# Reordering work at the borders of a two-layer decoder: clears, taps, released banks and last rows

### What is the reference?

```python
x = _layernorm(x + _L0_attn_ref(x, ...))
x = _layernorm(x + _L0_xattn_ref(x, ctx_4096, ctx_4096))
x = _layernorm(x + _L0_ffn_ref(x, ...))
x = _layernorm(x + _L1_attn_ref(x, ...))                     # the state space
x = _layernorm(x + _L1_xattn_ref(x, ctx_4096, ctx_4096, ...)) # the second attention
x = _layernorm(x + _L1_ffn_ref(x, ...))                      # the routed layer

# opening of the state space
gate, xBC, dt = jnp.split(hidden_states @ in_proj_w.T, [INTER, INTER + CONV_DIM], axis=-1)
xBC = silu(causal_conv(xBC, conv_w, 4 taps) + conv_b)
x, Bm, Cm = jnp.split(xBC, [INTER, INTER + NG * SS], axis=-1)
dt = jnp.clip(jax.nn.softplus(dt + dt_bias), DT_MIN, DT_MAX)
cs = jnp.cumsum(dt * A)                    # A = -(1 .. 128), one value a head
seg = cs[..., :, None] - cs[..., None, :]  # exp(seg), lower triangle, weighs C B^T

# routed layer
base = xf @ W_base.T + b_base
rw, sel = jax.lax.top_k(xf @ W_router.T, 2)
rw = jax.nn.softmax(rw, axis=-1)
lora = jnp.einsum('ter,te,eor->to', jnp.einsum('td,erd->ter', xf, A), w, B) * SCALING
out = base + lora
```

### Which lines change?

Four places change. In both attentions VectorE runs `skip` where the next pair would enter rather than where it would project, that is ahead of the norm's factors. In the opening of the state space GpSimd splits the first weights first and clears and selects when the dt chain has reached `DT_LINK`; ScalarE takes silus, parts and the first chunk's two taps in another order. In the routed layer ScalarE makes the high part of the first row ahead of the high parts of `w` and `b`, and VectorE takes the factors of the last two rows in slot 3 rather than slot 1. At its end VectorE leaves the gather of row 6 until after the low part of the last row and makes an `offset` of -mean * rstd for the six early rows, which ScalarE then normalizes; the early rows are stored in pairs on ScalarE's signal, and the last two one by one.

```diff
--- before.py
+++ after.py
@@ -520,7 +520,7 @@
                     dve.wait_ge(probs_ready, PAIRS * NU + 2)
                     dve.sem_inc(ring_s.freed, SKIPPED)
 
-                run(dve, enter, project, attend, last_project=skip)
+                run(dve, enter, project, attend, last_enter=skip)
 
             @block.tensor
             def _(pe):
@@ -1170,7 +1170,21 @@
             @block.gpsimd
             def _(pool):
                 nc.gpsimd.iota(rate_i, pattern=[[-1, NH]], base=-1, channel_multiplier=0).then_inc(rate_made, 1)
-                pool.wait_ge(normed, B)
+
+                def low(dst, src, high_part, done):
+                    nc.gpsimd.tensor_tensor(dst, src, high_part.bitcast(F32), ALU.subtract).then_inc(done, 1)
+
+                def split_bc(turn):
+                    for m in range(2):
+                        pool.wait_ge(bc_hi, nth(turn, 2, m))
+                        carry(pool)
+                        low(ygl[m][:, :, :], raw_bc[:, :, m * P:(m + 1) * P], ygh[m][:, :, :], bc_lo)
+
+                split_bc(0)
+                for n in range(2):
+                    pool.wait_ge(wi_hi, n + 1)
+                    low(wil[n][:, :, :], raw_in[n][:, :, :], wih[n][:, :, :], wi_lo)
+                pool.wait_ge(dt_chain, DT_LINK)
                 carry(pool)
                 nc.gpsimd.memset(diff_s[:, :], 1.0).then_inc(diff_made, 1)
                 nc.gpsimd.memset(diff_l[:, :, :], 0.0).then_inc(diff_made, 1)
@@ -1183,20 +1197,6 @@
                                             pattern=[[-1, B], [0, P]], channel_multiplier=1).then_inc(diff_made, 1)
                 pool.wait_ge(diff_made, 3 + 2 * PARTS)
                 pool.sem_inc(summed, 2)
-
-                def low(dst, src, high_part, done):
-                    nc.gpsimd.tensor_tensor(dst, src, high_part.bitcast(F32), ALU.subtract).then_inc(done, 1)
-
-                def split_bc(turn):
-                    for m in range(2):
-                        pool.wait_ge(bc_hi, nth(turn, 2, m))
-                        carry(pool)
-                        low(ygl[m][:, :, :], raw_bc[:, :, m * P:(m + 1) * P], ygh[m][:, :, :], bc_lo)
-
-                split_bc(0)
-                for n in range(2):
-                    pool.wait_ge(wi_hi, n + 1)
-                    low(wil[n][:, :, :], raw_in[n][:, :, :], wih[n][:, :, :], wi_lo)
 
                 def step(g, k, ch, n, i):
                     pool.wait_ge(wo_hi, n * 2 + 2)
@@ -1258,8 +1258,6 @@
 
                 def project(n, i, use0, gate_free):
 
-                    for half in range(2):
-                        tap(first_place(use0 + half), half, col(n, C_TAP + 3), col(n, C_BIAS))
                     for half in range(2):
                         silu(first_place(use0 + half), xs[:, i, half], half, xs_ready)
                     for half in range(2):
@@ -1322,11 +1320,14 @@
                 bc_silu(first_place(1), 1)
                 act.wait_ge(bc_ready, 2)
                 bc_half(0, first_place(3), 3)
+                bc_silu(first_place(2), 2)
                 piece(1)
+                act.wait_ge(bc_ready, 3)
+                tap(first_place(4), 0, col(0, C_TAP + 3), col(0, C_BIAS))
                 piece(2)
-                for u in (2, 3):
-                    bc_silu(first_place(u), u)
+                bc_silu(first_place(3), 3)
                 act.wait_ge(bc_ready, 4)
+                tap(first_place(5), 1, col(0, C_TAP + 3), col(0, C_BIAS))
                 project(0, 0, 4, 1)
 
                 def step(g, k, ch, n, i):
@@ -2228,6 +2229,7 @@
         applied, biased, x_hi, hw_hi = (sem(n) for n in ("applied", "biased", "x_hi", "hw_hi"))
         gap_ready, odds_ready, routed, hw_ready, chain = (sem(n) for n in ("gap", "odds", "routed", "hw", "chain"))
         normed, stored = sem("normed"), sem("stored")
+        offset = sb("offset", [P, EARLY])
 
         ring_x = Banks(tiles("x", 2), sem("x_filled"), sem("x_freed"))
         ring_h = Banks(tiles("h", 1), sem("h_filled"), sem("h_freed"))
@@ -2239,10 +2241,14 @@
 
             @block.sync
             def _(sp):
-                for b in range(0, B, 2):
-                    sp.wait_ge(normed, b + 2)
-                    sp.dma_start(out[b:b + 2, :, :].rearrange("b t d -> t b d"), res[:, b:b + 2, :]).then_inc(stored, 16)
-                sp.wait_ge(stored, 16 * (B // 2))
+                for first in range(0, EARLY, 2):
+                    sp.wait_ge(x_hi, B + first + 2)
+                    sp.dma_start(out[first:first + 2, :, :].rearrange("b t d -> t b d"), res[:, first:first + 2, :])\
+                        .then_inc(stored, 16)
+                for b in range(EARLY, B):
+                    sp.wait_ge(normed, b - EARLY + 1)
+                    sp.dma_start(out[b, :, :], norm.row(b)).then_inc(stored, 16)
+                sp.wait_ge(stored, 16 * (EARLY // 2 + B - EARLY))
 
             @block.gpsimd
             def _(pool):
@@ -2261,9 +2267,12 @@
             def _(act):
                 raw.wait(act)
                 nc.scalar.activation(ah[:, :, :], raw["a"][:, :, :], ACT.Copy).then_inc(w_hi, 1)
-                nc.scalar.activation(wh[:, :, :], raw["w"][:, :, :], ACT.Copy).then_inc(w_hi, 1)
-                nc.scalar.activation(bh[:, :], raw["b"][:, :], ACT.Copy, scale=SCALING).then_inc(w_hi, 1)
                 act.sem_inc(ring_h.freed, 1)
+
+                def high(s, j):
+                    bank = ring_x.to_read(act, s, j)
+                    nc.scalar.activation(xh[j][:, :, :], bank[:, :].rearrange("p (k n) -> p k n", k=KT),
+                                         ACT.Copy).then_inc(x_hi, 1)
 
                 def slot(s, j):
                     if live(s, 1):
@@ -2273,14 +2282,19 @@
                         bank = ring_t.to_read(act, s - 2)
                         nc.scalar.activation(hh[:, j], bank[:, 0:P], ACT.Copy).then_inc(hw_hi, 1)
                     if live(s, 0):
-                        bank = ring_x.to_read(act, s, j)
-                        nc.scalar.activation(xh[j][:, :, :], bank[:, :].rearrange("p (k n) -> p k n", k=KT),
-                                             ACT.Copy).then_inc(x_hi, 1)
+                        high(s, j)
+                    if is_first(s):
+                        nc.scalar.activation(wh[:, :, :], raw["w"][:, :, :], ACT.Copy).then_inc(w_hi, 1)
+                        nc.scalar.activation(bh[:, :], raw["b"][:, :], ACT.Copy, scale=SCALING).then_inc(w_hi, 1)
                     if live(s, 1):
                         act.wait_ge(gap_ready, s)
                         nc.scalar.activation(odds[:, :], gap[:, :], ACT.Exp).then_inc(odds_ready, 1)
 
                 run_slots(act, slot, DEPTH)
+                act.wait_ge(chain, LINKS * B + 1)
+                for b in range(EARLY):
+                    nc.scalar.activation(norm.row(b), norm.row(b), ACT.Identity, scale=norm.rstd[:, b:b + 1],
+                                         bias=offset[:, b:b + 1]).then_inc(x_hi, 1)
 
             @block.vector
             def _(dve):
@@ -2304,6 +2318,7 @@
 
                 def slot(s, j):
                     b, i = s - 1, 1 - j
+                    last = isinstance(s, int) and s == B + 1
                     link = Chain(dve, chain, LINKS, b)
                     if live(s, 2):
                         dve.wait_ge(biased, s - 1)
@@ -2311,6 +2326,7 @@
                         norm.apply(xs[:, j], s).then_inc(applied, 1)
                     if is_first(b):
                         split_rest()
+                    if is_first(b - 2 if isinstance(b, int) else b):
                         norm.factors(dve, EARLY)
                     if live(s, 3):
                         bank = ring_f.to_read(dve, s - 3, i)
@@ -2328,7 +2344,7 @@
                         carry(dve)
                         link(nc.vector.max_index(top_at[:, :], top[:, :], logits))
                         link(nc.vector.tensor_copy(chosen[:, :], top_at[:, 0:TOP]), wait=False)
-                    if live(s, 3):
+                    if live(s, 3) and not last:
                         ring_f.wait_taken(dve, s - 3)
                         norm.gather(dve, s - 3)
                     if live(s, 0):
@@ -2357,10 +2373,14 @@
                                                 h[:, i, 0:ER].rearrange("p (e r) -> p e r", e=E1),
                                                 route[:, :].unsqueeze(2).to_broadcast([P, E1, R1]), ALU.mult)\
                             .then_inc(hw_ready, 1)
-                    if isinstance(s, int) and s == B + 1:
+                    if last:
+                        ring_f.wait_taken(dve, s - 3)
+                        norm.gather(dve, s - 3)
                         norm.factors(dve, 0, EARLY)
-                        for b in range(EARLY):
-                            norm.apply(norm.row(b), b).then_inc(normed, 1)
+                        early = slice(0, EARLY)
+                        nc.vector.scalar_tensor_tensor(out=offset[:, :], in0=norm.mv[:, early, 0], scalar=-1.0,
```

(2 more changed lines are left out.)

### What did one profiled run look like?

The page is one execution under the profiler, slowest core; times in us unless marked ns, Lnnn a source line. Parts: engine busy times, 40 slices in busy tenths (PEclk is TensorE's granted clock), DMA queues, the critical chain, the costliest instruction groups (busy, mean ns, idle before and its releaser), DMA issues. The chain is left out here.

```text
span 2245.7 us, 43174 instructions
## 1 busy us (share of the span) xinstructions
PE 2105.3 (94%) x14464; PEld 1649.0 (73%) x14464; DVE 1611.6 (72%) x2383; ACT 1185.5 (53%) x1723; POOL 931.4 (41%) x675
## 2 busy tenths in 40 slices
PE   7998787999999999999999999999999879999977
PEld 5666676778778877877878877877877665775656
DVE  5656866885786687588588488488578558668677
ACT  4444415773674575476376376277366236566541
POOL 0111022782583485386188178178258201011021
PEclk9999988999999999999999999999999889999988
DMA  3000202110011011011011011011010020010000
GB/s 132 10 19 1 62 1 80 54 58 24 32 55 38 29 58 38 15 57 53 14 44 67 0 58 60 8 44 57 14 42 28 0 99 2 11 44 2 1 1 38
DMA packets 39445, 81.35 MB, mean 36 GB/s; under 512 B 8712, under 2 KB 10376, under 8 KB 39368
## 3 DMA queue, kind: packets, MB, share of 16 engines
q1 hardware_dynamic: 39288, 80.01, 10.5%
q0 software_dynamic: 80, 0.26, 0.1%
HBM read 77.37 MB, written 2.88 MB: 36 GB/s over the span
## 5 line engine op out<-in xcount | busy, mean ns | idle before, releaser
L1402 DVE SCALAR_TENSOR_TENSOR m_conv<-m_x,m_par,m_conv 128x508 f32<-128x508 f32 (+2 forms) x384 | 283.8, 739 | 25.7 <-ACT m_conv L1245 3.7
L1480 DVE TENSOR_TENSOR m_decay<-m_decay,m_cb 128x1024 f32<-128x1024 f32 x128 | 223.1, 1743 | 69.8 <-ACT m_decay L1346 69.8
L1216 POOL TENSOR_TENSOR m_yg<-m_yg,m_gate 128x512 f32 (+1 forms) x126 | 217.8, 1728 | 127.5 <-ACT m_gate L1358 106.3
L226 PE MATMUL m_x<-m_x_high,m_wih 128*128 128x512 f32 x512 | 220.2, 430 | 0.6 <-DVE m_conv L1402 0.6
L1346 ACT ACTIVATE m_decay<-m_decay 128x1024 f32<-128x1024 f32 x128 | 136.0, 1062 | 144.4 <-DVE m_decay L1489 144.4
L1517 DVE TENSOR_TENSOR m_ygl<-m_yg,m_ygh 128x512 fp32r<-128x512 f32 x128 | 88.6, 692 | 171.0 <-ACT m_ygh L1238 170.1
L1238 ACT ACTIVATE m_ygh<-m_yg 128x512 fp32r<-128x512 f32 x128 | 80.5, 630 | 239.7 <-PE m_y L226 233.1
L1188 POOL TENSOR_TENSOR m_wil<-m_raw_in,m_wih 128x1024 fp32r<-128x1024 f32 x64 | 206.9, 3234 | 0.0
L226 PE MATMUL m_y<-m_woh,m_ygh 128*128 128x512 f32 x512 | 202.7, 396 | 2.2 <-DVE m_ygl L1517 1.4
L226 PE MATMUL m_x<-m_x_high,m_wil 128*128 128x512 f32 x512 | 201.0, 393 | 0.0
L226 PE MATMUL m_y<-m_wol,m_ygh 128*128 128x512 f32 x512 | 200.3, 391 | 0.0
(11 more groups left out here) (378 smaller groups left out, 5219.8 us busy)
## 6 DMA issues: line engine op xcount, KB each, us to landing
m_raw_in<-in_w_chunks SPq DMA_DIRECT2D x64, 512.0 KB, 3.3
m_raw_out<-in_w_out SPq DMA_DIRECT2D x64, 256.0 KB, 3.4
a_raw<-in_w_attn SPq DMA_DIRECT2D x4, 1024.0 KB, 9.9
m_raw_bc<-in_w_bc SPq DMA_DIRECT2D x8, 512.0 KB, 4.1
a_xin<-in_x SPq DMA_DIRECT2D x4, 512.0 KB, 3.8
res<-in_x SPq DMA_DIRECT2D x1, 2048.0 KB, 17.6
l_cin<-in_ctx SPq DMA_DIRECT2D x8, 256.0 KB, 2.7
m_diff_s<-cs_parts SPq DMA_DIRECT2D x128, 6.0 KB
```

The source lines that it names most:

```text
L226: ins = nc.tensor.matmul(out, a, b, start=first and k == 0 and m == 0, stop=last and k == n - 1 and m == 2)
L1216: nc.gpsimd.tensor_tensor(y, y, gate[:, i, half], ALU.mult).then_inc(gated, 1)
L1402: ins = nc.vector.scalar_tensor_tensor(out=acc[:, :, d:], in0=bank[:, :, :P - d], scalar=taps(TAPS - 1 - d), in1=acc[:, :, d:], op0=ALU.mu ...
L1480: nc.vector.tensor_tensor(decay[:, half], decay[:, half], cb[:, 4 * half:4 * half + 4, :].rearrange("p b l -> p (b l)").unsqueeze(1) .to_b ...
```

### What were the times without the change?

| | us |
|---|---|
| median of 3 runs | 2250.6 (2250.32 to 2251.27) |
| profiled execution, its own time | 2247.48 |
| its span in the trace | 2245.7 |

### What happened to the run time?

Run time stayed within half a per cent, down by 0.26%.

| | before | after |
|---|---|---|
| median of 15 runs each, us | 2250.3 (2245.8 to 2251.3) | 2244.2 (2240.1 to 2249.4) |
| ratio | | 0.9974, 95% interval 0.9966 to 0.9983 |
| profiled execution, its own time, us | 2247.5 | 2248.0 |
| its span in the trace, us | 2245.7 | 2246.3 |

The change makes the kernel 0.26% faster, about 5.9 us by the ratio. The forecast was 10.5 us; the median lies just above the forecast range. The executions of the changed kernel spread over 9 us, and the profiled one lies 3.8 us above the median, so its span can't be set against the span before as a whole. It is read by stages.

What follows compares the result with a forecast made beforehand. TensorE was taken to set the pace of the long middle, so only borders where it waits could gain. The terms -6.5 - 3.0 + 1.2 - 2.2 = -10.5 gave 2240.1 us, range 2236.5 to 2244.0.

Steps and rivals of the forecast that it cites:

- The second attention, forecast -6.5 us: End of the second attention: releasing the skipped banks before the norm factors ends TensorE's 6.56 us wait, minus 6.5 us.
- The first attention, forecast nothing: Output products of the first attention: they had no such wait for the release, so no gain.
- The factors of the two late rows, forecast +1.2 us: Routed layer, slot 3: some 3 us of factors fall where VectorE has about 1 us to spare, plus 1.2 us.
- The end, forecast -3.0 us: Kernel's end: six early rows (2.83 us) leave VectorE for ScalarE, 3.6 us in parallel; last store half as large: minus 3.0.
- The weight copies behind the first x copy, forecast nothing: Moving the weight copies behind the first x copy gains nothing, since the weight split still ends near the same time.
- The opening of the state space, forecast -2.2 us: State space's opening: TensorE gains its 1.96 us wait, dt chain about 1.5, taps free 2.7 on VectorE; counted minus 2.2.
- The way to slower, that GpSimd's clears and selects stretch VectorE: State space's opening: 9.6 us of GpSimd beside dt chain and convolutions adds some 15 us, ending near 2255; slower 0.03.

### Why was the prediction wrong?

The forecast was a gain of 10.5 us to 2240.1 us, with a range up to 2244.0; measured were 2244.2 us, a gain of 5.9 us (2.9 in a second measurement, whose median was 2247.9 us). The gain comes from one line, and the routed layer gave part of it back. That is the main cause, and each half of it was run alone: with the early release of the skipped banks in the second attention alone the kernel took 2243.0 us against 2250.3, ratio 0.9973; with the routed layer's changes alone it took 2253.7 us, ratio 1.0014. The direction was right for the reason given, the largest term. That the median came so near to the range is luck, as single executions of the changed kernel lie between 2240.1 and 2249.4 us.

- **The second attention, forecast -6.5 us: right.** TensorE had waited 6.56 us for VectorE's release, which stood behind the norm factors. With the release moved ahead of them, the first output ran at once, the second waited for GpSimd's split, and the last addition came at 2169.04 in the trace of that line alone (forecast 2168.9). The border shortened by 6.5 us there, and by 4.9 us in the profiled execution of the whole change, where the clock fell to half behind the wait of 1.78 us and the second output took 4.21 us instead of 2.66. The forecast counted those products at the full clock only; of the five traces with the early release two show 2.66 us and three 4.21.
- **The first attention, forecast nothing: right.** Its first output had no wait before and has none after. Its second output, behind the same wait of 1.82 us, took 2.65, 3.70, 2.63 and 3.82 us in four traces without the early release there, and 4.21, 3.61, 2.64 and 4.20 us in four with it, so it is the clock and not the change.
- **The factors of the two late rows, forecast +1.2 us: the step that failed.** It was sized by VectorE's spare time in slot 3, and loosely at that: some 3 us of factors less about 1 us to spare would have been 2, and no row showed the 1 us. What was missed is that the factors stand ahead of the addition of the first row, and that this addition frees the output bank for the third row. TensorE waited 2.83 us for it in all three traces that have the factors there, and the clock then fell: the next 15 output products took 5.30 us where the same products had taken 3.75 before. With the factors back in slot 1 the wait is gone and the routed layer takes 65.99 us instead of 70.35, so the term was 4.4 us and not 1.2; with them in slot 3 but behind the addition, TensorE waits 1.6 us for a later low part, near the forecast's term, and the layer takes 69.2. The factors were also longer than in slot 1, 3.9 us instead of 2.9, because their second step took 1.25 us instead of 0.17 beside a GpSimd addition.
- **The end, forecast -3.0 us: too large.** Measured from the last output product, 12.62 us instead of 13.78, that is -1.2. VectorE's part was shorter by 2.1 us: the last row's addition starts 3.12 us after the last product instead of 5.20. But ScalarE needed 4.33 us for the six rows (3.6 had been counted), and its first pair is stored from 2238.47 on, just 3.3 us ahead of the last rows, so that the last stores queue behind the pairs: the transfers run without a break from 2239.4 to 2244.9, at 375 GB/s in the mean, where before they had stood still between the early rows and the last. From the start of the last normalization to the end it took 5.1 us instead of 4.2. The half-sized store saved nothing. ScalarE's part and the new order of the stores weren't run apart.
- **The gather moved behind the last low part, not counted:** TensorE's wait for that low part ahead of the last output products shrank from 1.66 to 0.86 us.
- **The weight copies behind the first x copy, forecast nothing: right.** The first output product started 8.60 us into the layer, 8.66 before.
- **The opening of the state space, forecast -2.2 us: it hung on the clock.** Alone it measured a ratio of 0.9994 (0.9985 to 1.0003). The reasons held: the wait of 1.96 us went, the 3.29 us step took 1.23 without its GpSimd neighbour, the taps cut VectorE's wait ahead of the first chunk's convolutions from 3.13 us to 0.50, and the next group's weights came too late to use all of it (ScalarE waited 1.24 us for them). The 1.23 us that the forecast read beside the 3.29 belongs to another operation, but a later step of the same form took 1.23 us too. What was missed is that TensorE, being early, then waits 1.48 us for the dt chain and 1.24 us for the first convolution. In three traces the clock was at half behind these waits, the next 12 products took 5.3 us instead of 2.9, and the state space took 1470.7 to 1471.0 us (1470.2 before); in two it was at full, and the state space took 1467.1 and 1467.4 us. In those two the clock was up earlier as well: its mean in the stretch of 10 us with the dt projection was 0.93 and 0.97, and 0.60 to 0.62 in the other three. What decides between the two in one execution isn't shown.
- **The way to slower, that GpSimd's clears and selects stretch VectorE: did not come.** The convolutions beside them took 2.30 us for three steps, as before; the selects themselves took 8.30 us instead of 7.22. All of that lies in the first select, which took 2.17 us instead of 1.08 beside a VectorE product of two SBUF inputs; the product kept its 1.22 us. The Trainium skill, GPSIMD Engine Reference, section Specifications, says that GpSimd shares its SBUF interfaces with VectorE, and that contention arises with VectorE instructions in a two-port mode or with two SBUF inputs. The traces agree for two inputs: the stretched step (3.29 against 1.23 us) and the product beside the first select have two SBUF inputs, the convolutions have one and the other in PSUM. A step with one SBUF input was stretched too, 1.87 against 0.69 us; no run shows which mode it was in.

Added up from rows of the profiled execution: -4.9 for the second attention's border, +2.2 for the routed layer with its end, +0.8 for the state space and -0.8 for the unchanged part of the second attention, and +3.3 ahead of the state space (1.6 of it the first attention's second output, 0.7 already there before that attention's end, 1.0 in unchanged code between), which is the +0.6 of the spans. The parts measured alone, by their ratios, give 0.27% + 0.06% - 0.14% = 0.19% of gain, beside 0.26 and 0.13% for the whole.

### What carries over to other kernels?

A release that stands behind unrelated work on the releasing engine is worth looking for first: here the row that showed it, 6.56 us, was a wait of TensorE whose releaser was an engine's queue and not an operation. Before work is moved into a slot, ask not only whether the engine has time there but which operation behind it frees a buffer; that operation goes first. And count a new wait on TensorE twice, once as idle time and once for the products behind it that may run at half the clock.

### What did the runs show of the hardware that was not expected?

The granted clock falls to 0.50, that is to 1.2 from 2.4 GHz, after waits of TensorE of only 1 to 3 us, and not each time. Behind the waits of 1.8 us between the two outputs of an attention, twelve products of 512 columns took, from the first start to the last, 2.6 to 2.7 us in some executions and 3.6 to 4.2 in others, with the same code ahead of them; behind waits of 1.48 and 1.24 us the clock was about 0.50 in three executions and 1.00 in two. This fits the spread of the changed kernel's executions from 2240.1 to 2249.4 us: the five longest of the 15 are the five with the lowest mean granted clock, 0.972. That this is the reason isn't shown: the executions of the kernel before spread over 5.4 us, too. The Trainium skill, TensorE: Matmul & The Clock Gate, section What's actually happening, says that one kernel showed 6, 11 or 14 slow products, depending on the moment at which it started. The traces here agree that the number varies: of the twelve products of the first attention's second output none followed at the slow distance of 0.42 us in three traces, and five to eight did in the other five.

A tiny VectorE step can be held up by GpSimd, too: the 128 x 2 step that took 0.17 us in slot 1 took 1.25 us in slot 3, in all three traces that have it there ahead of the addition. In the profiled execution of the change it ran beside a GpSimd addition of 1.27 us that began 0.04 us ahead of it, and it ended within 0.03 us of that addition's end.
